# First attention as one unrolled pipeline over half sequences, and the last feed-forward tile over six PSUM banks

**Profile.** One profiled execution on the slowest core, in us unless ns is written; L12 is line 12 of the kernel. 1 busy time (PEld: TensorE's weight loads), 2 busy tenths in 40 slices (PEclk: granted clock), 3 DMA queues, 4 the chain that ended last, 5 costly groups with the idle time before them and its releaser, 6 DMA issues. The chain is left out here.

```text
span 2519.3 us, 45734 instructions
## 1 busy us (share of the span) xinstructions
PE 2137.1 (85%) x16928; PEld 1090.8 (43%) x16928; DVE 1920.0 (76%) x2534; ACT 1386.9 (55%) x3450; POOL 1119.6 (44%) x520
## 2 busy tenths in 40 slices
PE   3454478999999999763999898988689999999996
PEld 1121135555555555331333333333355555555553
DVE  7545668989899998364777777773688888899993
ACT  4334356666666666420355555556456666666663
POOL 1001068777777777000000000000677777777770
PEclk8677789999999999975799999999899999999999
DMA  2000031112121111112011111110311111111111
GB/s 55 0 0 0 0 113 31 44 35 47 32 46 34 44 35 31 46 63 75 24 46 46 46 42 40 44 43 13 109 36 39 39 39 39 39 39 39 39 34 39
DMA packets 91499, 101.14 MB, mean 40 GB/s; under 512 B 13337, under 2 KB 58593, under 8 KB 91157
## 3 DMA queue, kind: packets, MB, share of 16 engines
q1 hardware_dynamic: 90693, 97.16, 14.8%
q0 software_dynamic: 592, 1.12, 0.1%
HBM read 35.98 MB, written 8.39 MB: 18 GB/s over the span
## 5 line engine op out<-in xcount | busy, mean ns | idle before, releaser
L1529 DVE TENSOR_REDUCE attn_b_NX<-attn_b_s 128x1 f32<-128x512 f32 (+3 forms) x608 | 384.7, 660 | 153.3 <-PE attn_b_s L1345 147.9
L809 POOL TENSOR_TENSOR ffn_RN<-ffn_SS,ffn_mhalf 128x16 f32<-128x16 f32 x128 | 372.5, 2910 | 283.1 <-DVE ffn_SS L755 282.8
L1472 ACT ACTIVATE attn_b_PT<-attn_b_s 128x1024 f32<-128x1024 f32 (+3 forms) x352 | 298.5, 870 | 293.9 <-PE attn_b_s L1374 289.2
L803 POOL TENSOR_TENSOR ffn_QK<-ffn_T 128x1024 f32<-128x1024 f32 x128 | 420.4, 3284 | 19.0 <-DVE ffn_T L703 18.8
L554 ACT ACTIVATE ffn_PB<-ffn_s,ffn_NM 128x128 f32<-128x128 f32 x1024 | 359.8, 384 | 100.2 <-DVE ffn_NM L725 100.2
L590 ACT ACTIVATE ffn_SQ<-ffn_w 128x1024 f32<-128x1024 f32 x128 | 131.1, 1024 | 311.8 <-DVE ffn_T L703 311.5
L797 POOL TENSOR_TENSOR ffn_PB<-ffn_PB,ffn_RDEN 128x1024 f32<-128x1024 f32 x128 | 242.7, 1896 | 24.2 <-DVE ffn_RDEN L688 24.2
L357 PE MATMUL ffn_w<-ffn_Wqkv,ffn_H 128*128 128x512 f32 x512 | 244.5, 600 | 9.1 <-ACT ffn_SQ L590 5.6
L1345 PE MATMUL attn_b_s<-attn_b_KS,attn_b_QS 72*128 72x512 bf16 (+3 forms) x768 | 230.8, 348 | 12.3 <-DVE attn_b_NX L1529 9.0
L554 ACT ACTIVATION_READ_ACCUMULATOR ffn_PB<-ffn_s,ffn_NM 128x1 f32 x1024 | 230.4, 225 | 0.0
L719 DVE TENSOR_TENSOR ffn_QK<-ffn_QK,ffn_RN 128x1024 f32<-128x1024 f32 x128 | 225.9, 1765 | 0.7 <-POOL ffn_RN L809 0.6
(11 more groups left out here) (212 smaller groups left out, 3953.2 us busy)
## 6 DMA issues: line engine op xcount, KB each, us to landing
ffn_Voff<-ffn_Vcur SPq DMA_DIRECT2D x248, 128.0 KB
attn_b_QS<-attn_b_qk_parts SPq DMA_DIRECT2D x192, 48.0 KB
attn_b_KS<-attn_b_qk_parts SPq DMA_DIRECT2D x192, 48.0 KB
ffn_H<-ffn_Y SPq DMA_DIRECT2D x64, 128.0 KB, 2.5
ffn_H<-ffn_U SPq DMA_DIRECT2D x64, 128.0 KB, 2.5
attn_b_qk_parts<-attn_b_RP SPq DMA_DIRECT2D x8, 768.0 KB, 3.5
ffn_rope<-in_ffn_rope_dram SPq DMA_DIRECT2D x4, 1024.0 KB, 7.9
attn_b_rope<-attn_b_OS SPq DMA_DIRECT2D x256, 16.0 KB
```

The source lines that it names most:

```text
L803: pool.tensor_tensor(QK[:, x % 2, :, :, :].rearrange("p c q k -> p (c q k)"), T1[:, :, :, :].rearrange("p c h k -> p (c h k)"), T2[:, :, : ...
L809: pool.tensor_tensor(RN[:, x % 2, :], SS[:, x % 2, :], mhalf[:, :], ALU.pow).then_inc(rnorm, 1)
L1472: act.activation(PT[:, j % 2, g:g + pack, 0:width], s2_ps[k % 2][:, 0:pack * pitch].rearrange("p (q w) -> p q w", q=pack)[:, :, 0:width], ...
L1529: dve.tensor_reduce(NX[:, m % 2, c, g:g + pack, i], s1_ps[k % 2][:, 0:pack * (hi - lo)].rearrange("p (q w) -> p q w", q=pack), AX_X, ALU.m ...
```

**Starting point.**

| | us |
|---|---|
| median of three runs | 2530.37 |
| profiled execution | 2521.43 |
| its span | 2519.3 |
| attention A, from the start to its last VectorE instruction | 316.9 |
| PE busy 2137.1, DVE 1920.0, ACT 1386.9, POOL 1119.6 | |
| stretch 185 to 240 us (one loop turn, 55.0 us): PE busy 25.48, DVE 29.68, ACT 20.23, POOL 5.73 | |
| granted TensorE clock there | 0.72 of full |
| stretch 700 to 800 us (feed-forward): PE busy 99.43, clock 1.00 | |

**Reference program.**

```python
# attention A, 16 heads of 16, sequence of 1024, on the normed x
xc = causal_depthwise_conv(x, conv_w, 4 taps) + conv_b
qk = xc @ qk_w.T                               # 256 channels
q = k = qk / max(norm_of_each_head(qk), 1e-12)
v = xc @ v_w.T
g = sigmoid(xc @ g_w.T + g_b)
state = (v * cos(t * freqs) + v * shifted_by_one(k)) * g
decay = gamma ** t
mem = cumsum(state * decay, axis=time) / (decay + 1e-6)
out = (mem * q) @ o_w.T
return layernorm(out) * ln_g + ln_b

# feed-forward layer, depth 2, ends each depth with
h = layernorm(shift_token(x)) * lg + lb
a, g = split(h @ w1 + b1)
x = x + (a * gelu(g)) @ w2 + b2
```

**Patch.** In attention A the loop is unrolled into eight windows, one a unit, with two to four buffers for most tiles. Query, gate and head-sum products, and what reads them, are signalled by halves of 512 columns. The clamp of the squared norm, the copy of the query product and the copy of the output product are gone: `Q` is formed straight from PSUM. The decay is folded: the scan multiplies by a ratio of neighbouring decays in place of ones, and the product with `rdecay` behind it is gone. The reciprocal becomes ln, exp and a Newton step on GpSimd. The centring of the output is folded into `Wo`, and the second norm runs inside the windows, two to three units behind. Sigmoids come in pairs, and one table set serves square, ln and exp. Loads are spread over two queues and several semaphores. In the feed-forward stage the last tile's six hidden products go to six different banks that are free by then, and the W2 product of the tile before it comes one step earlier.

```diff
+            if phase == "w2" and g - lag == LAST - 1:
+                at = 2
...
+        def mlp_bank(g, half, j):
+            if g == LAST:
+                bank = {(1, 0): w0_ps[0:HC, 0, :], (1, 1): w0_ps[0:HC, 1, :], (1, 2): w1_ps[0:HC, 0, :],
+                        (0, 0): w1_ps[0:HC, 1, :], (0, 1): s_ps[0:HC, 0, :], (0, 2): s_ps[0:HC, 1, :]}
+                return bank[half, j]
+            return m_ps[0:HC, {(1, 0): 0, (1, 1): 1, (1, 2): 0, (0, 0): 1, (0, 1): 0, (0, 2): 1}[half, j], :]
...
                     hidden(g, 1, 1)
                     hidden(g, 1, 0)
+                    if g == LAST:
+                        hidden(g, 1, 2)
+                        hidden(g, 0, 2)
+                        hidden(g, 0, 1)
+                        hidden(g, 0, 0)
...
         @block.gpsimd
+            for c in range(CT):
+                pool.wait_ge(s_rexp, 1)
+                pool.tensor_tensor(residue[:, :], decay1[:, c, :], rdecay[:, c, :], ALU.mult).then_inc(s_residue, 1)
...
+                pool.tensor_tensor(rdecay[:, c, 1:T], rdecay[:, c, 1:T], decay1[:, c, 0:T - 1], ALU.mult).then_inc(s_ratio, 1)
+            for n in range(NU):
+                pool.wait_ge(gated, 2 * n + 2)
+                pool.tensor_tensor(G[:, n % 4, :], G[:, n % 4, :], decay[:, n % CT, :], ALU.mult).then_inc(decayed, 1)
...
         @block.tensor
+            for w in WINDOWS:
+                for j in e_norm_at(w):
+                    e_mean(j)
+                more = w % CT == 1 and w + 2 < NU
+                if more:
+                    gate(w + 1)
+                if w + 1 < NU:
+                    query(w + 1)
+                if more:
+                    gate(w + 2)
+                if w + 1 < NU:
+                    square_sum(w + 1)
+                    value(w + 1)
+                for j in e_product_at(w):
+                    e_product(j)
...
         @block.scalar
+            def inverse_norm(n):
+                for h in range(2):
+                    act.wait_ge(ss_mm, 2 * n + h + 1)
+                    if n >= 2:
+                        act.wait_ge(q_ready, 2 * (n - 2) + h + 1)
+                    act.activation(RN[:, n % 2, h, :], ss_ps[:, h, :], ACT.Ln, scale=float(2 ** 20)).then_inc(lnq, 1)
+                    act.wait_ge(lnq, 2 * n + h + 1)
+                    act.activation(RN[:, n % 2, h, :], RN[:, n % 2, h, :], ACT.Exp, scale=-0.5, bias=shift[:, :])\
+                       .then_inc(rnorm, 1)
...
+            for w in WINDOWS:
+                for j in e_norm_at(w):
+                    e_inverse(j)
+                more = w % CT == 1 and w + 2 < NU
+                if more:
+                    act.preload_act_table_set("sigmoid_and_others")
+                    sigmoid(w + 1)
+                if w + 1 < NU:
+                    square(w + 1)
+                if more:
+                    sigmoid(w + 2)
+                    act.preload_act_table_set("natural_log_exp_and_others")
+                if w + 1 < NU:
+                    inverse_norm(w + 1)
+                for j in e_product_at(w):
+                    e_square(j)
         @block.vector
...
-            dve.reciprocal(rdecay[:, :, :], rdecay[:, :, :]).then_inc(s_tab, 1)
...
+            def e_output(j):
+                dve.wait_ge(e_rstd, j + 1)
+                if j:
+                    dve.wait_ge(e_added, j)
+                dve.scalar_tensor_tensor(out=gained[:, :], in0=e_bank(j, 0), scalar=lg[:, 0:1], in1=ers[:, j % 2, :],
+                                         op0=ALU.mult, op1=ALU.mult).then_inc(e_gained, 1)
+                dve.wait_ge(e_gained, j + 1)
+                x = X[:, half(j)]
+                dve.scalar_tensor_tensor(out=x, in0=gained[:, :], scalar=lb[:, 0:1], in1=x,
+                                         op0=ALU.add, op1=ALU.add).then_inc(e_added, 1)
...
+            for w in WINDOWS:
+                if w < NU:
+                    n, b, c = w, w // CT, w % CT
...
                     for h in range(2):
+                        dve.wait_ge(rnorm, 2 * n + h + 1)
+                        dve.scalar_tensor_tensor(out=Q[:, PAD + h * 512:PAD + (h + 1) * 512], in0=RN[:, n % 2, h, :],
+                                                 scalar=1e12, in1=qk_ps[:, h, :], op0=ALU.min, op1=ALU.mult)\
+                           .then_inc(q_ready, 1)
...
+                    dve.tensor_tensor(A[:, :], cos[:, c, :], Q[:, PAD - 1:PAD - 1 + T], ALU.add).then_inc(kcos, 1)
+                for j in e_norm_at(w):
+                    e_output(j)
+                if w < NU:
...
+                    dve.tensor_tensor(a, v_ps[:, :, :], a, ALU.mult).then_inc(av, 1)
...
+                    dve.tensor_tensor(A[:, :], A[:, :], G[:, n % 4, :], ALU.mult).then_inc(avg, 1)
...
+                    dve.tensor_tensor_scan(M[:, :], rdecay[:, c, :], A[:, :], 0.0, ALU.mult, ALU.add).then_inc(summed, 1)
...
+                    dve.tensor_tensor(OUT[:, b % 2, c, :], M[:, :], Q[:, PAD:PAD + T], ALU.mult).then_inc(out_ready, 1)
+                if w == 1:
+                    convolve(NB - 1)
```

More of the change, by code:

```diff
@@ L35 @@
 CT = 2
-TABLES = 1 + 10 * CT + 2
+TABLES = 1 + 10 * CT + 1
 BH, BD = 16, 8
@@ L431, in hidden @@
             def hidden(g, half, j):
[L432 to L433 removed]
+                pe.matmul(mlp_bank(g, half, j), W1[:, g // NT, half, j, :], HN[:, :], start=True, stop=True)\
                   .then_inc(gate_mm if half else value_mm, 1)
@@ L443, in _ @@
                 g = mlp_at(i, "value1")
-                if g is not None:
+                if g is not None and g < LAST:
                     pe.wait_ge(gelu, 3 * g + 3)
@@ L853, in attn_a_stage @@
[L853 to L869, removed]
@@ L870, in attn_a_stage @@
-        s_gained, s_added = sem("gained"), sem("added")
-        NWA = 13
+        decay, decay1, rdecay = (sb(n, [P, CT, T]) for n in ("decay", "decay1", "rdecay"))
+        residue = sb("residue", [P, T])
+        SQ, RN = sb("SQ", [P, 2, 2, 512]), sb("RN", [P, 2, 2, 512])
+        Q = sb("Q", [P, PAD + T])
+        A, M = sb("A", [P, T]), sb("M", [P, T])
+        G = sb("G", [P, 4, T])
+        OUT = sb("OUT", [P, 2, CT, T])
+        nsq, nrs = sb("nsq", [P, 2, 512]), sb("nrs", [P, 2, 512])
@@ new lines, in attn_a_stage @@
+        esq, ers = sb("esq", [P, 2, 512]), sb("ers", [P, 2, 512])
+        gained = sb("gained", [P, 512])
+        qk_ps, ss_ps, v_ps, e_ps = (ps(n, [P, 2, 512]) for n in ("qk", "ss", "v", "e"))
+        XC = XIN
+        turns, ang = M, A
+        s_gamma, s_pos, s_ident, s_shared, s_w = (sem(n) for n in ("gamma", "pos", "ident", "shared", "w"))
+        s_x = [sem(f"x{b}") for b in range(NB)]
+        s_set, s_gp, s_tab, s_trig, s_sin = (sem(n) for n in ("set", "gp", "tab", "trig", "sin"))
+        s_rln, s_rexp, s_residue, s_newton, s_dr, s_ratio = (
+            sem(n) for n in ("rln", "rexp", "residue", "newton", "dr", "ratio"))
@@ new lines, in attn_a_stage, with half, e_bank @@
+        kcos, v_mm, av, avg, summed, out_ready = (sem(n) for n in ("kcos", "v_mm", "av", "avg", "summed", "out_ready"))
+        o_mm, e_squared, e_var, e_ln, e_rstd, e_gained, e_added = (
+            sem(n) for n in ("o_mm", "e_squared", "e_var", "e_ln", "e_rstd", "e_gained", "e_added"))
+        NCH = NB * T // 512
+        NU = NB * CT
+        NHALF = NB * 2
+        WINDOWS = range(NU + 3)
+        def half(h):
+            return slice(h * 512, (h + 1) * 512)
+        def e_bank(j, k):
+            return v_ps[:, k, :] if j == NHALF - 1 else e_ps[:, k, :]
@@ L877, in _ @@
             sp.dma_start(gamma[:, :], d["gamma"]).then_inc(s_gamma, 16)
[L878 to L886, removed]
+            sp.dma_start(freqs[:, :], d["freqs"]).then_inc(s_pos, 16)
+            for b in range(2):
+                sp.dma_start(XIN[:, b, :].rearrange("p (t c) -> p t c", c=P),
+                             d["x"][b].rearrange("(t p) c -> p t c", p=P)).then_inc(s_x[b], 16)
+            for n in ("centre", "mean", "eps", "identb"):
+                sp.dma_start(keep[n][:, :], d[n]).then_inc(s_shared, 16)
+            for dst, src in ((cw[:, :], d["conv_w"]), (cb[:, :], d["conv_b"]), (gb[:, :], d["g_b"]),
+                             (lg[:, :], d["ln_g"]), (lb[:, :], d["ln_b"]), (shift[:, :], d["shift"]),
+                             (Wg[:, :, :], d["g_wT"].rearrange("k (c n) -> k c n", c=CT)),
                              (Wq[:, :, :], d["qk_wT"].rearrange("k (c n) -> k c n", c=CT)),
@@ L896, in _ @@
[L896 to L904, removed]
+                             (Wo[:, :, :], d["o_wT"].rearrange("(c k) n -> k c n", c=CT))):
@@ L906, in _ @@
         @block.tensor
         def _(pe):
[L908 to L917, removed]
@@ L918, in _ @@
-            pe.wait_ge(s_w, 16 * NWA)
-            pe.wait_ge(norm.s_out, norm.chunks)
-            def product(banks, weights, source):
-                for h in range(2):
[L923 to L927, removed]
-                for c in range(CT):
[L929 to L938, removed]
```

(157 more changed lines are left out.)

237 lines of the change are left out of this document (117 added, 120 removed).

**Forecast.** The prediction took a ring of waits through one set of buffers to bound attention A's loop. The stage saves about 149 us (near 168 in place of 317), the drains 8: 2530 - 149 - 8 = 2373 us, range 2348 to 2405.

**Outcome.** New time over old: 0.9457, so faster.

The new kernel takes 2389.14 us (median of four runs, 2386.58 to 2395.7), the kernel before beside it 2527.94 us. The ratio is 0.9457, 95% interval 0.9432 to 0.9482: about 139 us less. The forecast was 2373 us with a range of 2348 to 2405.

A forecast was written before the change was run, and what follows sets the result against it.

The forecast's parts named there:

- a ring of waits through one set of buffers: Attention A's loop: claimed that these waits, not a saturated engine, bound it at 27.5 us a unit, VectorE busy for 14.8.
- VectorE sets the pace: Attention A's units: VectorE's instructions, folded norm's passes included, sum to 10.3 us a unit; 12 us with allowances, 96 for eight.
- 1.7 us a unit for GpSimd and table loads: Attention A's units: 1.2 us a unit for GpSimd working beside VectorE, 0.5 for the windows with two table loads.
- The clock: Attention A's units: TensorE needs some 9.5 us a unit at full clock, which fits if the clock stays up.
- The norm behind the loop: Attention A's second norm, 33 us behind the loop: folded into the units as two VectorE passes, 1.5 us a unit together.
- 12 us behind the last unit: End of attention A: the tail left behind the last unit takes 12 us.
- The head: Attention A before the units: about 55 us, with 16.5 us of trigonometry ahead of norm and three convolutions; 13 us reciprocal gone.
- The drains: Ends of both feed-forward stages: 4.8 us W2 product leaves the path, part perhaps lost to half clock; 4 us each, 8 together.

**Why the prediction was right, and where its terms were off.**

**The main cause.** The kernel became 139 us faster because attention A no longer lets VectorE wait. Its eight units of 128x1024 took 193.9 us and take 94.5 us. VectorE was idle for 82.3 us of them and is idle for 4.4; its own work fell by 21.5 us. The forecast said that a ring of waits through one set of buffers bounded the loop, and that VectorE would set the pace once it was broken. The waits were there and went; it was not buffers alone, since `Q`, `A` and `M` still have one each.

Two edits of the new kernel show what carries it. With every query product made to wait until the unit before has written its output product, and nothing else changed, 59.0 of the 99.4 us came back (kernel 2447.8 us). With two VectorE products added to each unit, about as long as the clamp and the decay product that the change removed, 18.3 us came back (2404.6 us), and 20.2 us when the wait was there too (2465.5 us, units 173.7 us). Two convolutions that now stand ahead of the units are 9.3 us of VectorE work more. 59.0, 20.2 and 9.3 leave about 11 us of the 99, which no run divides: the copy of the output product (3.9 us busy), fewer table loads, buffers and signals by halves. This is a sum of what the new kernel loses, and not a division of what the old one waited for: the added wait is not one of the old kernel's, and the old kernel's 19.2 us of waits for the output product have no run of their own.

**VectorE sets the pace.** Right. The sum was 10.3 us a unit from rows of the kernel before; undisturbed units measured 10.0. To this the forecast added 1.7 us a unit for GpSimd and table loads, 12 us for each; the units together were forecast at 101 us with their convolution and took 94.5. Three things lie in the difference. Only five of the eight pairs of passes of the second norm, 1.5 us each, fall into the units, and the other three into the stretch behind them; the forecast counted all eight. The windows with two table loads cost nothing beyond at most one wait of 2.2 us. GpSimd was counted too low where it did cost: 3.0 to 4.2 us a pair of units, for three of the four pairs, against 2.4 for each. It met the gate product and the scan, and not the Q product as before.

**The clock.** The forecast took 9.5 us of TensorE a unit at full clock and said that this would fit if the clock stayed up. The granted clock over the eight units was 0.88, with 9.2 us busy a unit. From 120 to 160 us it was 1.00, and there TensorE was busy for 34.2 of the 40 us with 74 products, 8.3 us for the 18 of a unit. It did fit.

**The norm behind the loop.** The forecast folded it into the units at 1.5 us of VectorE each and left 12 us behind the last unit. It costs 1.5 us, and 12.0 us are left of 40.4. For the 12 us the forecast gave no sum, so this agreement says nothing of a mechanism.

**The head: the term that was mis-sized.** The time to the first Q product was put at about 55 us and measured 84.9, even 2.3 us longer than before, though it now holds three convolutions in place of one. The error has three parts, which overlap:

- The second half of the trigonometry was counted at 8.2 us, as before. GpSimd now builds the decay tables beside it, and it took 19.7. With GpSimd held back it took 8.2 again.
- The norm of the input was counted as if its chunks overlapped. They form a ring: inverse root, norm output on VectorE, the next centring product into the bank just read, square, and the next inverse root on ScalarE. A round took 4.21 us (46.05 to 50.26 us), at a granted clock of 1.00, while ScalarE works for 2.5 of them. The kernel before copied each centred chunk out of its bank at once, and its chunks followed each other every 1.72 us (the lines below show three of these copies); with its later passes its whole norm took 22.2 us of VectorE's timeline. In the new kernel 33.2 us passed from the first norm output to the last, convolutions included. The ring also stood still while the trigonometry held VectorE: ScalarE had idle time of 19.2 us up to 43.4 us.
- From the last norm output at 73.6 us to the first Q product 11.3 us passed, for gates, squares, and both sines with a table load on either side. The sum had no term for it.

```profile
29.37 0.69 DVE L130 COPY attn_a_XN<-attn_a_bank 128x512 f32<-128x512 f32 x1 [1.02 <-PE attn_a_bank L101]
31.08 0.69 DVE L130 COPY attn_a_XN<-attn_a_bank 128x512 f32<-128x512 f32 x1 [1.03 <-PE attn_a_bank L101]
32.80 0.69 DVE L130 COPY attn_a_XN<-attn_a_bank 128x512 f32<-128x512 f32 x1 [1.03 <-PE attn_a_bank L101]
```

Holding back GpSimd's work alone brought the first Q product 5.5 us forward (kernel 2382.1 us), spreading the trigonometry between the norm outputs alone 6.4 us (2375.8 us). Neither alone recovers the 30 us; both together were not tried, and the copy was not put back.

**The drains.** A drain is the end of a feed-forward stage, from the last tile's sum to the last addition. The forecast took the W2 product of 4.8 us out of each one's path, gave part of it back for half clock, and counted 4 us each. Measured in the profile were 5.9 and 4.6, and with this part alone the kernel fell from 2525.1 to 2513.5 us. In the first drain the way from the end of the norm to the first hidden product fell by 4.4 us, which is the W2 product's. The hidden products took 7.1 us in place of 6.65: they run in one piece over six banks, but half of them at a granted clock of 0.64, so half clock did take something back. The forecast had no term for the other 1.9 us: the norm ahead of them became shorter (9.05 us from the sum in place of 10.94), because its two products ran at full clock right behind the moved W2 product, 1.03 and 1.13 us in place of 2.04 and 2.07. The six banks alone gained nothing there; in the second drain of the kernel with this part alone, at a granted clock of 1.00, the hidden products took 5.4 us.

**Net.** Head +30 us, units -6.5, behind the units 0, drains -2.5 against the forecast, and 3.6 us in stages that the change does not touch: 24.6 us in the traces. The kernel before was 6.5 us faster in its profile than its median of 2527.9, and that median was 2.4 us below the one the forecast started from. Taken off the 24.6 us they leave 16 us, by which the measured time lies above the forecast. It stayed in the range of 2348 to 2405 us because the terms that carry the gain, 10.3 us a unit and the 12 us behind the units, were sound, and in part by luck: the head's miss alone would have brought 2403 us, and smaller misses the other way took 9 us off.

**What to carry to other kernels.**

When an engine is busy for only half of a loop in which each unit waits for the one before, add up the busiest engine's instructions for one unit: once the next unit's chain can run beside them, that sum becomes the pace, here 10.0 us against 10.3 summed. Here that took another order on TensorE and ScalarE and second buffers for the squares and the inverse norm, while VectorE's own tiles kept one. Count a prologue as a chain, not as busy time: here a ring through two PSUM banks took 4.21 us a chunk, where the kernel before, which copied each chunk out first, took one in every 1.72 us, and work that was put on GpSimd came back as 11.5 us of VectorE time. Then check that removed or moved work is charged where it lands.

**What the runs showed of the hardware.**

In these traces GpSimd and VectorE held each other up by whole instructions. In the new kernel GpSimd multiplies the gates of two units by the decay, one product a unit:

```profile
150.32 5.65 POOL L941 TENSOR_TENSOR attn_a_G<-attn_a_G,attn_a_decay 128x1024 f32<-128x1024 f32 x2 [18.18 <-ACT attn_a_G L1092]
```

One such product takes 2.35 us alone, as at 85.22 us in the kernel before. VectorE's gate product started at 150.75 and took 3.01 us in place of 1.23. GpSimd's second product took the other 3.3 us. VectorE's scan took 4.32 us in place of 2.29 and ended 2.1 us after GpSimd did (158.11 against 155.97 us). Ahead of the units, instructions with one input slowed as well: 2.72 us in place of 0.69. The Trainium skill, "SBUF — State Buffer", in its section "Who interferes with whom", says that VectorE with two inputs in SBUF, or in a mode with two ports, and GpSimd take a shared pair of ports in turn, the later one waiting for the whole instruction. By that rule, the trace agrees: GpSimd's first product ends at 150.32 + 2.35 = 152.67, and 1.23 us for the gate product behind it give 153.9 us, against 153.76 measured.

A switch of ScalarE's function table cost 1.28 us and no more: in the units the activation ahead of it ended as it began, and the next one began as it ended.

```profile
127.26 1.40 ACT L1092 ACTIVATE attn_a_G<-attn_a_ss,attn_a_gb 128x512 f32<-128x512 f32 x2
128.68 1.28 ACT L1165 ACT_TABLE_LOAD   x1
129.97 0.60 ACT L1107 ACTIVATE attn_a_RN<-attn_a_ss 128x512 f32<-128x512 f32 x1
```

The Trainium skill, "ScalarE: Activation LUTs", section "What ACT_TABLE_LOAD costs", gives 1283 ns for the load, which the trace confirms, and 1380 ns for a drain beside it, which the rows above do not show: the gap between the sigmoid and the logarithm is 1.31 us in all. The measurement decides here.
